# A graph network kernel: one-hot products and edge products of TensorE in alternation

**Profile.** The page is one execution under the profiler, slowest core; times in us unless marked ns, Lnnn a source line. Parts: engine busy times, 40 slices in busy tenths (PEclk is TensorE's granted clock), DMA queues, the critical chain, the costliest instruction groups (busy, mean ns, idle before and its releaser), DMA issues. The chain is left out here.

```text
span 5462.5 us, 75047 instructions
## 1 busy us (share of the span) xinstructions
PE 3594.6 (66%) x24417; PEld 2874.0 (53%) x24418; DVE 2740.9 (50%) x4426; ACT 1434.3 (26%) x2398; POOL 2711.9 (50%) x2029
## 2 busy tenths in 40 slices
PE   2399897898778978787878867200000014999998
PEld 1266675666556656565655655200000014999998
DVE  7366565565555645565555545574565316114303
ACT  0001233344445445455545545300000000000000
POOL 5788888788677877777777766000000150000000
PEclk9655555555555555555555555555555556999999
DMA  4234778898888888878787887423332222788886
GB/s 116 55 104 122 133 160 157 157 181 168 154 172 177 195 169 170 193 187 186 182 177 180 183 173 172 142 119 124 124 126 122 98 54 94 262 292 293 292 290 196
DMA packets 953422, 908.30 MB, mean 166 GB/s; under 512 B 739765, under 2 KB 826837, under 8 KB 948209
## 3 DMA queue, kind: packets, MB, share of 16 engines
q1 hardware_dynamic: 146059, 504.37, 28.6%
q10 hardware_dynamic: 671742, 288.90, 26.6%
q0 software_dynamic: 135472, 112.82, 10.7%
HBM read 558.46 MB, written 267.02 MB: 151 GB/s over the span
## 5 line engine op out<-in xcount | busy, mean ns | idle before, releaser
L441 POOL DMA_INDIRECT rows_mem<-node_projections,gidx x1600 | 2346.9, 1467 | 471.7 <-issue 432.3
L1240 PE MATMUL ps<-w_edge,feats 64*125 64x128 f32 x3200 | 1258.4, 495 | 123.5 <-DVE rows_mem L654 120.8
L1241 PE MATMUL ps<-wq,feats 128*125 128x64 f32 x3200 | 1088.4, 442 | 0.0
L1240 PEld LDWEIGHTS ps<-w_edge,feats 64*125 64x125 f32 x3200 | 784.6, 304 | 388.6 <-issue 160.8
L1241 PEld LDWEIGHTS ps<-wq,feats 128*125 128x125 f32 x3200 | 788.4, 308 | 362.2 <-issue 362.2
L1260 PE MATMUL ps<-count_mem 128*128 128x196 f16 x3136 | 605.5, 369 | 483.1 <-ACT ps L1032 465.3
L651 DVE TENSOR_TENSOR rows_mem<-ps,rows_mem 125x256 f32<-125x256 f32 x400 | 168.6, 422 | 1348.4 <-PE ps L1241 1094.0
L1027 ACT ACTIVATE count_mem<-ps,sixteen 128x392 f16<-128x392 f32 x784 | 451.8, 576 | 1324.6 <-PE ps L1260 966.9
L1260 PEld LDWEIGHTS ps<-count_mem 128*128 128x128 f16 x3136 | 457.7, 150 | 556.8 <-issue 525.7
L667 DVE TENSOR_TENSOR count_mem<-turned_lists,key_no 128x1568 f16<-128x1568 f16 x392 | 699.0, 1783 | 55.6 <-PE ps L1260 55.6
L1279 PE MATMUL ps<-ident,seg 125*65 125x125 f32 x1 | 0.5, 471 | 815.8 <-DVEq L759 815.8
(11 more groups left out here) (223 smaller groups left out, 2455.6 us busy)
## 6 DMA issues: line engine op xcount, KB each, us to landing
ring<-capped_counts SPq DMA_DIRECT2D x245, 784.0 KB, 4.5
feats<-in_edge_q SPq DMA_DIRECT2D x200, 500.0 KB, 5.1
counts_to_turn<-count_mem ACTq DMA_DIRECT2D x49, 1568.0 KB, 16.1
messages<-msg_mem SPq DMA_DIRECT2D x200, 253.9 KB
seg<-messages SPq DMA_DIRECT2D x20, 2539.1 KB
running_sums<-seg ACTq DMA_DIRECT2D x20, 2539.1 KB
feats<-in_edge_k SPq DMA_DIRECT2D x200, 250.0 KB, 4.8
capped_counts_turned<-count_mem ACTq DMA_DIRECT2D x49, 784.0 KB, 7.0
```

The costliest lines, as they stand in the source:

```text
L441: gp.indirect_dma_start(gat[:, u, j, :], None, table, bass.IndirectOffsetOnAxis(ap=gidx[:, u, j:j + 1], axis=0), bounds_check=last_node, o ...
L1240: pe.matmul(o[:, 0:2 * DIM], kf[h * DIM:(h + 1) * DIM, u, c * ROWS:(c + 1) * ROWS], w_edge[h * DIM:(h + 1) * DIM, :], start=True, stop=True)
L1241: m = pe.matmul(o[:, 2 * DIM:3 * DIM], qf[:, u, t * ROWS:(t + 1) * ROWS], wq[:, :], start=True, stop=True)
```

**Starting point.**

| | us |
|---|---|
| median of 3 runs | 5501.24 |
| lowest to highest | 5470.59 to 5509.41 |
| the profiled execution's own time | 5464.3 |
| its span in the profile | 5462.5 |
| TensorE busy | 3594.6 |
| VectorE busy | 2740.9 |
| GpSimd busy | 2711.9 |
| ScalarE busy | 1434.3 |

**Computes.**

```python
src_h = h[src]
se = jnp.concatenate([src_h, eh], axis=-1)
msg = jax.nn.leaky_relu(se @ W_msg, NEG_SLOPE).reshape(E, H, d)
q = (jnp.concatenate([qrh, qeh], axis=-1) @ W_q / temp).reshape(E, H, d)
k = (se @ W_k).reshape(E, H, d)
att = jnp.sum(q * k, axis=-1)
m = jax.ops.segment_max(att, dst, num_segments=N)
e = jnp.exp(att - jax.lax.stop_gradient(m)[dst])
...
m = deg_inv_sqrt[row][:, None] * x[col]
x = jax.ops.segment_sum(m, row, num_segments=n) * deg_inv_sqrt[:, None]
```

**Modification.** The one-hot products of a half are issued one behind each fp32 product, in place of all eight behind all eight. The waits for marks and for a free bank move with them, so the first one-hot product, with its waits, now stands behind the first key product. The signal `edge_mm` is still on the last query product, which now stands behind seven one-hot products. The function that issued all eight (`meet`) becomes one that reads the addresses and returns a function for a single product; the recount branch, behind a test, calls it eight times in a row as before.

```diff
                 for h in range(2):
+                    products = None if first else meetings((i - 1) * (2 * RING) + 2 * u + h, h, count, first_views)
                     if not (first and u == 0):
                         pe.wait_ge(edge_v_done, g * 2 + h - 1)
                     for c in range(TILES // 2):
                         t = h * (TILES // 2) + c
                         o = ps[0:ROWS, 4 + t // 2, (t % 2) * 3 * DIM:(t % 2 + 1) * 3 * DIM]
                         pe.matmul(o[:, 0:2 * DIM], kf[h * DIM:(h + 1) * DIM, u, c * ROWS:(c + 1) * ROWS], w_edge[h * DIM:(h + 1) * DIM, :], start=True, stop=True)
+                        if products:
+                            products(2 * c)
                         m = pe.matmul(o[:, 2 * DIM:3 * DIM], qf[:, u, t * ROWS:(t + 1) * ROWS], wq[:, :], start=True, stop=True)
-                    m.then_inc(edge_mm, 1)
-                    if not first:
-                        meet((i - 1) * (2 * RING) + 2 * u + h, h, count, first_views)
-
-            def meet(o, s, to, views):
+                        if c == TILES // 2 - 1:
+                            m.then_inc(edge_mm, 1)
+                        if products:
+                            products(2 * c + 1)
+
+            def meetings(o, s, to, views):
...
-                pe.wait_ge(to.marked, o + 1)
-                for q in range(OCT):
+
+                def product(q):
+                    if q == 0:
+                        pe.wait_ge(to.marked, o + 1)
                     if q % 4 == 0:
                         pe.wait_ge(to.free, frees[q // 4])
                     pe.matmul(windows[:, bass.ds(places[q], KEYS)], in_lane[:, s, q, :], in_key[:, s, q, :],
                               start=False, stop=False, skip_group_check=True).then_inc(to.met, 1)
+                return product
```

More of the change, by code:

```diff
@@ L1372, in _ @@
                     for s in range(2):
-                        meet(i * 2 + s, s, recount, again_views)
+                        multiply = meetings(i * 2 + s, s, recount, again_views)
+                        for q in range(OCT):
+                            multiply(q)
                 pe.wait_ge(built, 2)
```

**Outcome.** New time over old: 1.0396, so slower.

The changed kernel takes 5704.44 us (median of 4 runs, 5695.81 to 5709.96) against 5485.91 us for the kernel before on the same chip (4 runs, 5464.28 to 5509.41). The ratio is 1.0396, with a 95% interval of 1.0342 to 1.045: it is slower. In the profiles the span goes from 5462.5 to 5694.0 us.

What follows compares the result with a forecast made beforehand. TensorE was taken to set the edge loop's pace: 67 us per block plus 5 us of bank waits makes 72 in place of 65, times 49 blocks about 360 us more, so 5870 us, range 5680 to 6150 us.

Steps and rivals of the forecast that it cites:

- The direction: Whole kernel: slower by over 1%, chance 0.88; within 1% and faster by over 1% had 0.06 each.
- The loop before: Edge loop before: TensorE's products, 13.2 us per group, the rest waits for ScalarE to empty a bank; 65 us per block.
- The wait for marks: Edge loop, each group: TensorE waits some 4.4 us while VectorE takes 5.24 us to finish the group's first one-hots.
- The bare period: Edge loop, per group: 5.24 + 2 x 6.2 - 0.8 = 16.8 us, or 67 us per block.
- The gain of alternation: Edge loop, each half group on TensorE: 0.4 us less, so 6.2 us in place of 6.61.
- The bank waits left over: Edge loop, per block: TensorE's waits for a window bank shrink from 10.6 us to 5 us.
- The place of the signal behind seven one-hots: Edge loop: the signal of TensorE's last fp32 product to VectorE comes later; no separate size given.
- The strongest way to the other side: Edge loop: half at 5.6 us, bank waits swallowed, block 62.6 us, kernel about 5390 us; faster by over 1% had 0.06.

**Why the prediction was right, and what in it was off.**

The main cause of the slower time is that TensorE now waits for one-hot matrices (marks) which VectorE cannot have ready. VectorE makes a group's first marks only after the previous group's edge work, and needs 5.24 us from TensorE's last fp32 product to their end. The kernel before spent those 5.24 us on eight one-hots and eight fp32 products (6.61 us). The change leaves one one-hot and one key product in that place. In the changed kernel TensorE waits 813.0 us for marks, in 191 of 196 groups, against 1.7 us before. When VectorE's order alone was changed so that the marks came a group earlier, and TensorE's instructions stayed as changed, that wait fell to 71.6 us and the kernel went from 5704.44 to 5343.31 us. When fp32 and one-hot products alternated only in the second half of each group, so that eight fp32 products again stood in front of the group's first one-hot, the wait was gone and the kernel took 5463.58 us, 0.5% less than the one before.

Point by point, for the forecast of 5870 us (5680 to 6150):

- The direction, and a time inside the range: right. The median is 166 us below the forecast, near the range's lower edge. The growth is 219 us (5704.44 - 5485.91), where 360 was forecast.
- The loop before, taken as products and waits for a bank alone: nearly so. Beside 465.3 us of bank waits TensorE also waited 71.6 us for VectorE in front of the key product; this became 54.6 us and changes little.
- The wait for marks, forecast as 4.4 us in each group: right. The trace of the changed kernel shows 4.5 us in 154 of its 191 waits, and 4.26 us on average (813.0 / 191).
- The bare period (from one group's first one-hot to the next one's, where no PSUM bank is waited for), forecast as 5.24 + 2 x 6.2 - 0.8 = 16.8 us per group: right. The trace shows 5.24 us on VectorE and 16.78 us from group to group.
- The gain of alternation, forecast as 0.4 us per half: the size nearly right, the make-up not, so that part of the hit is luck. A half takes 6.08 in place of 6.61 us, 0.53 us less. The forecast read from the kernel before that the fp32 product ahead of a one-hot takes 0.47 us and the others 0.67 on average, and let part of each fp32 start hide beside a one-hot. In the trace only the query products gain. These are two starts of the kernel before, a query product and the key product behind it, and then five lines of the changed kernel, where L1244 is the query product, L1266 the one-hot and L1241 the key product:

```profile
2017.09 0.68 PE L1241 MATMUL ps<-wq,feats 128*125 128x64 f32 x2
...
2017.70 0.79 PE L1240 MATMUL ps<-w_edge,feats 64*125 64x128 f32 x2
```

```profile
2017.04 0.57 PE L1244 MATMUL ps<-wq,feats 128*125 128x64 f32 x2
...
2017.19 0.25 PEld L1266 LDWEIGHTS ps<-count_mem 128*128 128x128 f16 x1
2017.40 0.37 PE L1266 MATMUL ps<-count_mem 128*128 128x196 f16 x1
...
2017.70 0.79 PE L1241 MATMUL ps<-w_edge,feats 64*125 64x128 f32 x2
...
2018.42 0.34 PE L1266 MATMUL ps<-count_mem 128*128 128x196 f16 x1
```

  The next product starts 0.61 us after a query product before (0.47 at the last of a half) and 0.36 us after it now, which saves 0.86 us per half. It starts 0.72 us after a key product in both kernels. The eight one-hots, 1.44 us in one block, take 0.14 us each ahead of a query product and 0.30 us ahead of a key product, 1.76 us in all, which costs 0.32 us. The load of one-hot weights at 2017.19 lies inside the query product that began at 2017.04. The Trainium skill, page "TensorE: Matmul & The Clock Gate", section "Architectural detail: the array is 16× 32×32, not 1× 128×128", says that TensorE's queue can pull a weight load ahead of products in flight; for the one-hot loads behind a query product this trace agrees.
- The bank waits left over: this is the term that was mis-sized. TensorE waits for ScalarE to empty a bank before one-hot products add into it. The forecast kept 5 us of this for each of the 49 blocks of nodes. The loop of 3410 us less 196 bare periods of 16.78 us leaves 121 us, or 2.5 us per block, for all waits beyond the bare period; the waits for a bank fell from 465.3 to 76.8 us. In the profiled executions the loop grew by 235 us in place of 360, and the 2.5 us too much, times 49, are 122 of these 125 us. The forecast's reason was that a slower TensorE fills the four banks later and so waits less. The direction fits, but the length of the loop alone does not set these waits: with only the first half of each group alternating the loop was as long, 3456 us, and the bank waits were 253.8 us. What sets them is open.
- The place of the signal behind seven one-hots, named as a further cost: it adds to the period only as product time, already in the sum. With the second half alone alternating the signal was as late and no loss was left; with the first half alone alternating the signal was early and the kernel took 5730.44 us.
- The reads of the one-hots' window addresses into TensorE's registers, which the change moved in front of a half's fp32 products, were not in the forecast. In the full change they cost little: moving them back behind the first key product gave 5698.72 us. They matter where the one-hots stay in a block of eight: the old order of products with the reads in front took 5583.76 us, 1.7% more than before. In the kernel with the early marks 162.7 us of idle time with no releaser named stood before the key product; no run moved the reads there.
- The strongest way to the other side, in which interleaving hides so much that the kernel takes about 5390 us: it did not come. It wanted a half of 5.6 us, and a half takes 6.08. It also wanted the bank waits gone, and that nearly happened (76.8 us left).

The expected gain of alternation was thus real, some 208 us of TensorE time (0.53 us x 392 halves), and shows once the marks are in time: with the marks made a group earlier in both kernels, alternation takes 5459.45 to 5343.31 us. The early marks alone, without alternation, gained only 30 us (5489.05 to 5459.45).

**What to carry to other kernels.**

Before interleaving two streams of instructions on one engine, list what each stream waits for and how long the producer needs from its own trigger: the block that is broken up may be what hides that latency. Here the interleaving needed the producer's order changed with it, and the two together gained 2.8% where the interleaving alone lost 4.0%. Where an engine also waits for a shared buffer, a new wait need not add in full, as it can take the place of an old one: here 813 us of new waits cost about 220 us, after 389 us of old waits and 208 us of product time had gone.

**What the runs showed of the hardware that was not expected.**

The granted TensorE clock on the page did not tell the speed of this loop. The page's clock rows of the changed kernel, and then of the same kernel with the early marks, in tenths of full speed over 40 slices:

```profile
PEclk9655555555555555555555555555555555999999
```

```profile
PEclk9999999999999999999999999999999999999999
```

The first was granted 0.50 through the loop, 1.2 GHz of the two levels, and the second 1.00, 2.4 GHz. Yet a one-hot, a query, a one-hot and a key product together take 1.52 us in both. From the kernel with the early marks:

```profile
2017.20 0.34 PE L1272 MATMUL ps<-count_mem 128*128 128x196 f16 x1
...
2017.34 0.57 PE L1250 MATMUL ps<-wq,feats 128*125 128x64 f32 x2
...
2018.72 0.34 PE L1272 MATMUL ps<-count_mem 128*128 128x196 f16 x1
```

The steps from 2017.20 to 2018.72 are those of the changed kernel from 2016.90 to 2018.42, to 0.01 us. Executions of one kernel say the same: with the early marks, one with a mean granted clock of 0.998 took 5345.81 us, and three at 0.595 to 0.596 took 5328.71, 5340.81 and 5354.49 us. So the 361 us between the two kernels do not come from a faster clock. Whether the recorded level or the array's real one differed is open; no run isolated it. The Trainium skill, "TensorE: Matmul & The Clock Gate", section "Seeing it yourself", warns that these clock events in a trace have been seen to be unreliable; the equal product times at 0.50 and 1.00 fit that.

The second is the price of reads into TensorE's registers. The kernel reads each one-hot's window address from a table. With eight fp32 products and then eight one-hots, and the reads in front of the fp32 products, they are issued straight behind a block of one-hots. At one such place, where a late bank had held up four one-hots, the next key product started 5.34 us after them; in the kernel before it started 0.76 us after four one-hots that had waited in the same way (2015.61 to 2016.37). That is one of the longest; behind all 47 such blocks the idle time was 134.8 us, 2.9 us each, and behind 168 blocks that nothing had held up it was 263.6 us, 1.6 us each. The profile names no releaser for this time; only moving the reads showed that it comes from their place, and how long a single read takes was not measured.
